# An attention and gated feed-forward layer: moving copies, splits and norms between VectorE and ScalarE

### What is the reference?

```python
# x: (2, 512, 512) f32; 32 query heads and 8 key/value heads of size 16
x = x + layernorm(attn(layernorm(x)))        # rope, causal softmax, out @ Wo.T
x = x + layernorm(ffn(layernorm(x)))

def ffn(x):                                  # w_gate, w_up: (1376, 512), w_down: (512, 1376)
    xf = x / 128
    inter = silu(xf @ w_gate.T) * (xf @ w_up.T)
    inter_q = trunc(clip(inter * 128, -128, 127)).astype(int8)
    down = inter_q @ w_down.T
    return trunc(clip(down * 128, -128, 127)).astype(int8)
```

### Which lines change?

TensorE's list has both products `W` of half 0 right after the transposes `O` of half 1, then two filler matmuls (`X`), then the transposes `OT` of half 1. VectorE no longer splits `wd1` ahead of the norm of half 0, nor `wd2` after chunk 0; ScalarE rounds both between the Silu steps and VectorE makes their low parts after chunks 0 and 1. ScalarE copies part 0 of `oT` of both halves. On ScalarE the pieces `gu03` and `gu10` stand behind the first copy of maxima, and `gu11` moves to the end of pair 0.

```diff
@@ -91,15 +91,16 @@
         ATTENTION += [("SM", j, i, u) if u < NPAIR * PU else ("S", j, i)]
         ATTENTION += [("V", 0, i)] * (j == 2 and i < TB) + [("T", j + 1)] * (i == T_AFTER)
 ATTENTION += [("S", 3, i) for i in range(3)] + [("O", 0), ("S", 3, 3), ("V", 1, 0), ("S", 3, 4), ("S", 3, 5)]
-ATTENTION += [("V", 1, 1), ("V", 1, 2), ("V", 1, 3), ("OT", 0), ("O", 1), ("W", 0, 0), ("OT", 1), ("W", 0, 1)]
+ATTENTION += [("V", 1, 1), ("V", 1, 2), ("V", 1, 3), ("OT", 0), ("O", 1), ("W", 0, 0), ("W", 0, 1), ("X", 2), ("OT", 1)]
 
 
 GU_EARLY, GU_LATE = [[f"gu{c}{k}" for c in cs for k in range(KD)] for cs in ((0, 1), (2, 3))]
 GU_MID = GU_LATE[0:2]
+WD_ALONG = ("wd1", "wd2")
 WD_SPLIT = [f"wd{i}" for i in range(len(WD_CUT) - 1)]
 
-BETWEEN = {(0, 1): "gu11", (1, 1): "gu12", (2, 0): "gu13"}
-SCALAR = [("T", 0)]
+BETWEEN = {(0, 1): "gu10", (0, 5): "gu11", (1, 1): "gu12", (2, 0): "gu13"}
+SCALAR = [("T", 0), ("H", "gu03")]
 for j in range(NPAIR):
     for i in range(SU):
         SCALAR += [("E", j, i)] + ([("H", BETWEEN[j, i])] if (j, i) in BETWEEN else [])
@@ -425,19 +426,17 @@
             high("gu01")
             high("gu02")
             copy_qT(2)
-            high("gu03")
             act.wait_ge(v_psum, 1)
             act.wait_ge(first_rstd, 1)
             for t in range(TB):
                 act.activation(vone[:, t, :, 0:HD], ps[:, V_BANK, t * P:(t + 1) * P].rearrange("p (g d) -> p g d", d=HD),
                                ACT.Copy, scale=rstd[:, t:t + 1]).then_inc(v_copied, 1)
             copy_qT(3)
-            high("gu10")
-
-            def copy_oT():
-                act.wait_ge(ot_psum, 2)
-                dst, src = oT_parts(1, 0)
-                act.activation(dst, src, ACT.Copy).then_inc(ot_copied[1], 1)
+
+            def copy_oT(half):
+                act.wait_ge(ot_psum, half + 1)
+                dst, src = oT_parts(half, 0)
+                act.activation(dst, src, ACT.Copy).then_inc(ot_copied[half], 1)
 
             for step in SCALAR:
                 if step[0] == "H":
@@ -459,9 +458,10 @@
                     act.wait_ge(pv_psum, TB * (half + 1))
                     act.activation(pv_sb[half][:, :], bank(PV_BANK), ACT.Copy).then_inc(pv_copied, 1)
 
+            copy_oT(0)
             for name in GU_LATE[2:KD]:
                 high(name)
-            copy_oT()
+            copy_oT(1)
             act.preload_act_table(ACT.Sqrt)
             for name in GU_LATE[KD:KD + 2]:
                 high(name)
@@ -491,6 +491,8 @@
                                scale=gate_scale[:, 0:1]).then_inc(silu_done, 1)
                 if c >= 1:
                     copy_qT2(c - 1)
+                if c < len(WD_ALONG):
+                    high(WD_ALONG[c])
             act.preload_act_table(ACT.Sqrt)
             copy_qT2(len(CHUNKS) - 1)
             for i, cols in enumerate(WIDE):
@@ -632,10 +634,8 @@
             for name in GU_MID:
                 split(name)
             for half in range(2):
-                for name in (("wd0", "wd1"), ("wd3",))[half]:
-                    split(name)
+                split(("wd0", "wd3")[half])
                 if half:
-                    copy_oT(0, 0)
                     copy_oT(0, 1)
                 t4 = bank(O_BANK[half]).rearrange("p (b e d) -> p b e d", b=TB, d=2 * HD)
                 dve.wait_ge(pvt_psum, half + 1)
@@ -706,8 +706,8 @@
                     dve.wait_ge(dve_step, after)
                     dve.tensor_copy(q_int[:, CH0[c] + cols.start:CH0[c] + cols.stop],
                                     f["q"][:, cols]).then_inc(interq_ready, 1)
-                if c == 0:
-                    split("wd2")
+                if c < len(WD_ALONG):
+                    low(WD_ALONG[c])
 
             for i, cols in enumerate(WIDE):
                 dve.wait_ge(down_psum, i + 1)
@@ -946,6 +946,8 @@
                     o_transposes(step[1])
                 elif step[0] == "W":
                     output(*step[1:])
+                elif step[0] == "X":
+                    keep_warm(step[1])
                 else:
                     half = step[1]
```

### What does the profiler show before the change?

How to read it: one execution, slowest core, us unless ns; L and a number is a source line. 1 busy time by engine, 2 the same in 40 slices (tenths; PEclk the granted TensorE clock), 3 DMA queues, 4 the chain that set the end, 5 groups by cost and what they waited for, 6 DMA issues and landing times.

```text
span 94.3 us, 1481 instructions; the slowest of 8 cores (90.9 to 94.3 us)
## 1 busy us (share of the span) xinstructions
PE 81.3 (86%) x529; PEld 61.9 (66%) x529; DVE 71.6 (76%) x169; ACT 48.4 (51%) x90; POOL 27.9 (30%) x43
## 2 busy tenths in 40 slices
PE   4999999998999599999999439997999999997300
PEld 1336898997785476734644337763999999997200
DVE  4761989977769588999999991449999997361790
ACT  5003545439999699985883801912682222263310
POOL 7902099300538989999200000000000000000000
PEclk9999999999999999999999965589999999999996
DMA  2989999998999999960000000000000000000003
GB/s 54 242 219 296 341 301 335 318 356 287 354 344 341 338 358 306 357 246 0 0 0 0 0 0 0 7 0 0 0 0 0 0 0 7 0 0 0 0 0 115
DMA packets 2599, 13.02 MB, mean 138 GB/s; under 512 B 288, under 2 KB 800, under 8 KB 1696
## 3 DMA queue, kind: packets, MB, share of 16 engines
q1 hardware_dynamic: 2448, 12.80, 42.4%
q10 hardware_dynamic: 144, 0.13, 0.4%
HBM read 12.66 MB, written 0.26 MB: 137 GB/s over the span
## 4 chain that ended last, share of the span: by engine, by line
PE 53%; DVE 24%; ACT 9%; DMA 7%; issue 2%; SPq 2%; DVEq 0%
PE ps L978 16%; PE ps L746 9%; DMA x<-x 7%; PE ps L908 7%; PE ps L994 6%; DVE wdl L620 5%; ACT guh L391 4%; PE ps L868 3%; DVE wdh L624 3%; PE ps L838 2%; DVE gul L620 2%; ACT qT L405 2%; PE ps L741 2%; DVE guh_mid L624 2%; PE ps L773 2%
## 5 line engine op out<-in xcount | busy, mean ns | idle before, releaser
L360 POOL TENSOR_TENSOR gul<-gu_raw,guh 128x256 fp32r<-128x256 f32 x24 | 17.9, 779 | 10.1 <-ACT guh L391 9.2
L603 DVE TENSOR_REDUCE mx<-ps 128x1 f32<-128x512 f32 (+3 forms) x24 | 13.3, 596 | 3.4 <-PE ps L846 3.3
L455 ACT ACTIVATE probs<-ps 128x384 f32<-128x384 f32 (+1 forms) x24 | 11.4, 532 | 3.3 <-PE ps L874 3.1
L868 PE MATMUL ps<-qT,kT 128*128 128x256 f32 (+2 forms) x32 | 10.9, 393 | 1.1 <-ACT qT L449 1.1
L789 PE MATMUL ps<-warm 128*128 128x512 bf16 x30 | 9.8, 494 | 1.3 <-POOL warm L325 1.3
L838 PE MATMUL ps<-kT,qT 128*128 128x512 f32 (+2 forms) x24 | 9.0, 396 | 0.3 <-ACT qT L405 0.2
L868 PEld LDWEIGHTS ps<-qT,kT 128*128 128x128 f32 x32 | 5.4, 190 | 4.5 <-ACT probs L455 2.3
L789 PEld LDWEIGHTS ps<-warm 128*128 128x128 bf16 x30 | 3.6, 122 | 6.5 <-issue 3.8
L908 PE MATMUL ps<-wo_raw,oT 128*128 128x256 f32 x16 | 6.5, 576 | 1.5 <-DVE oT L630 1.5
L978 PE MATMUL ps<-gul,x2h 128*128 128x384 f32 (+2 forms) x32 | 7.6, 319 | 0.0
L391 ACT ACTIVATE guh<-gu_raw 128x768 fp32r<-128x768 f32 x8 | 6.7, 843 | 0.0
(11 more groups left out here) (114 smaller groups left out, 185.3 us busy)
## 6 DMA issues: line engine op xcount, KB each, us to landing
gu_raw<-gu SPq DMA_DIRECT2D x2, 1536.0 KB, 16.2
wd_raw<-wd SPq DMA_DIRECT2D x1, 2816.0 KB, 15.9
gu_raw<-gu SPq DMA_DIRECT2D x1, 1408.0 KB, 24.3
x<-x SPq DMA_DIRECT2D x4, 256.0 KB, 4.7
wq<-wq SPq DMA_DIRECT2D x1, 1024.0 KB, 9.5
wo_raw<-wo SPq DMA_DIRECT2D x1, 1024.0 KB, 20.4
gu_raw<-gu SPq DMA_DIRECT2D x1, 1024.0 KB, 27.4
wk<-wk SPq DMA_DIRECT2D x1, 256.0 KB, 5.8
```

Of the source, the lines that this page charges most:

```text
L360: ins = pool.tensor_tensor(lo[:, cols], raw[:, cols], hi[:, cols], ALU.subtract)
L455: act.activation(probs[half][:, 2 * pair + e, o:end], ps[:, S_BANK[n % len(S_BANK)], 0:end - o], ACT.Exp, scale=float(SCALE)).then_inc(exp ...
L603: dve.tensor_reduce(mx[j][:, qb, heads[0]:heads[-1] + 1], bank(max_bank(u))[:, 0:(qb + 1) * P * len(heads)].rearrange("p (e n) -> p e n", ...
L868: pe.matmul(dst, kT[:, j, e, kb * P:(kb + 1) * P], src, start=(kb < TB - 1), stop=False, skip_group_check=True)
```

### How long did it take before?

| what | value |
|---|---|
| timed runs, median (lowest to highest) | 95.72 us (94.42 to 95.76) |
| the profiled execution: its time, its span | 96.21 us, 94.3 us |
| spans of the other cores in that execution | 90.9 to 92.5 us |
| busy share of the span: TensorE, VectorE, ScalarE, GpSimd | 86%, 76%, 51%, 30% |
| chain that ended last, by engine | TensorE 53%, VectorE 24%, ScalarE 9%, DMA 7% |
| one ScalarE copy of a 768-column gate piece (L391), mean of 8 | 843 ns |

### Faster or slower?

Change in run time: -4.7%.

The changed kernel takes 91.02 us (median of 4 runs, 90.70 to 91.28) where the kernel before takes 95.38 us (4 runs in all): a ratio of 0.9529, 95% interval 0.9466 to 0.9592. The profiled execution took 90.70 us; its spans are 88.3 to 88.7 us on all eight cores, where they were 90.9 to 94.3.

A forecast was written before the change was run, and what follows sets the result against it. The prediction took VectorE to bound the end of the attention. From a full-clock core's span, 91.1 - 1.8 (there) - 0.25 (front) is 89.05, plus 1.9 between span and time makes 90.95; forecast 91.0 us, range 89.7 to 92.9.

The forecast's parts named there:

- VectorE, not TensorE, bound the end of the attention: Between the last products with the values and the first with Wo, TensorE waits for VectorE, delayed by the split of wd1.
- 1.8 us at full clock there: End of the attention on a core at full clock: last W ends at about 57.9 us instead of 59.7, saving 1.8.
- The clock as the larger term: Behind the value products: core 3 at half clock took 94.3 us against 91.1; filled waits should keep most cores at 2.4 GHz.
- About 0.25 us at the front: First maxima: TensorE's 1.07 us wait goes, ScalarE carries one more 0.84 us piece in pair 0; about 0.25 us gained.
- Rounding wd1 and wd2 between the Silus costs nothing: Feed-forward part: the rounding falls into ScalarE's waits of 1.5 to 2 us while TensorE is busy without a gap; no change.
- The sum: Whole kernel: 91.1 - 1.8 - 0.25 is 89.05, plus 1.9 us between span and time makes 90.95; forecast 91.0 us.

### Why was the prediction right, and which of its terms were off?

The main cause of the way from 95.38 to 91.02 us is the split of wd1, 2.66 us of VectorE's time that stood ahead of the norm of half 0 (49.27 to 51.93 us on core 3 before). TensorE had ended the products with the values and waited behind it, and while it waited some cores' clock fell to 1.2 GHz. With that split alone put back on VectorE the changed kernel took 96.11 us instead of 91.02; about 1.0 of these 5.1 us is a last store that landed later, the rest is the wait and the clock. With the two down-weight rounds moved alone, the end of the attention went from 8.68 us at full clock to 6.39, and no core fell.

**VectorE, not TensorE, bound the end of the attention.** Right. In the changed kernel TensorE's first product with Wo follows the transposes of half 1 without a wait; before, it waited 1.49 us there for VectorE's copy.

**1.8 us at full clock there.** The prediction added up the end of the attention in the old and in the new order and took the difference. It was 1.64. The difference hides two terms of opposite sign: the move of wd1 brought 2.29 (8.68 to 6.39), and the rest of the change at that place gave 0.65 back (6.39 to 7.04): leaving the two filler matmuls out measured 0.43 of it, and the remaining 0.22 belongs to the new order of the second W ahead of the transposes of half 1 together with the copies of oT, which no run took apart. Both schedules behind the 1.8 were also too short, and the difference hid it: on core 2 before, the first product with Wo starts 4.39 us ahead of the end of the last one, where the prediction had 4.03; after, the products with Wo end 6.58 us behind those with the values, where it had 6.1.

**The clock as the larger term.** The prediction put the half clock of the slowest core above the order of the work. The mechanism is right, the size is not. Filler matmuls in the two waits of the kernel before, with VectorE as late as ever, kept all eight cores at 2.4 GHz and took the median from 95.63 to 93.35 us; by the ratio it is 1.3 us (0.2 to 2.5). The prediction read 3.2 us off one execution (94.3 less 91.1), of which the end of the attention has 2.8; the half clock there went from 55.0 to 61.8 us, where the prediction had 63 as its end. The order of the work brought 2.2 us, so the clock is not shown to be the larger term. In the change the fillers are not what holds the clock: without them it held too. The Trainium skill, TensorE: Matmul & The Clock Gate, section "What's actually happening", says that the default state is throttled and that activity releases the throttle; the trace agrees on one core, with 1.40 of 4 us of work around the fall to 0.50 before, and 3.78 of 4 and a clock of 1.00 after. Five cores with the same waits kept 1.00, and why those did is open.

**About 0.25 us at the front.** Two of ScalarE's roundings of gate weights were moved behind its first copy of maxima, and a third one to the end of the first pair of heads. This term was mis-sized by more than half: it measured 0.56 in the trace (23.12 to 22.56 from the first transposes of maxima to the copy of the second products with the values), and with these three pieces alone put back that stretch was 23.13 again and the time 91.82 us. The prediction took TensorE's wait of 1.07 us as the gain and a whole piece of 0.84 us as its price, and had ScalarE without idle time in the 10 us behind. ScalarE did wait there, ahead of its first exp (core 3 before):

```profile
32.35 1.25 ACT L455 ACTIVATE probs<-ps 128x512 f32<-128x512 f32 x2 [0.78 <-PE ps L874]
```

The time to take was ScalarE's. With two pieces out of the way its first copy of maxima came 1.45 us sooner behind the transposes; one of the pieces went into that wait and cost 0.13; the extra piece at the end of the first pair cost 0.73 from start to start, less than its duration of 0.84. That leaves 0.6.

**Rounding wd1 and wd2 between the Silus costs nothing.** Right: from the norm's statistics to the last down products it is 24.36 us before and 24.34 after. It is close, though: each round takes 1.48 us (the prediction had 1.7), and the second fills a wait that was 1.50 us long before. The Trainium skill, Perfetto Trace Analysis, section "Optimizing Scalar/DVE Operations", says that offloading work to ScalarE may make sense where VectorE is saturated; the trace agrees for this place, where ScalarE waited 1.5 to 2.4 us between Silus.

**The sum.** That 91.0 was met to 0.02 us is partly luck. The sum starts from the span of a core that kept its clock, 91.1 + 1.9 = 93.0 us, so the size of the clock term does not enter it; the kernel before with its clock held took 93.35, which is 0.35 more. The order took off 2.3 us from there (93.35 to 91.02; 2.2 in the stretches) and not 2.05. The two errors cancel.

### What carries over to other kernels?

Filler work on an engine is free only where nothing behind it in that engine's list is on the chain: look for the first instruction that another engine waits for, and see what stands ahead of it. Where the granted clock falls behind TensorE's waits in the trace, price the clock as well as the wait, on the slowest core and not on the median one, and over several executions; a trace in which only some cores fall shows both prices side by side. When a piece is moved on an engine that sets the pace, take the engine's own start-to-start times and its own waits, not the wait of the engine that it releases.

### What did the runs show of the hardware?

Cores with the same waits do not share the same clock: before, all eight had the two waits and worked 0.89 to 1.06 of the 2 us from 52 to 54, and in the profiled execution cores 3, 5 and 7 fell; in another run cores 4 and 6 had the lowest mean clock (0.953).

The store that ScalarE issues last landed 2.7 to 3.9 us after its issue in two kernels, on all eight cores, and 1.8 to 2.2 us in the five others, with the same bytes and queue. On core 0 of the kernel with wd1 and wd2 moved alone, the bytes of both last stores had moved by 88.5 us and the late one landed at about 90.6; in the changed kernel they had moved by 88.0 and it landed at about 88.2. So on this core it is the end of the store that comes late, not its bytes. What delays it was not tried.

VectorE's two operations on eight columns of maxima take 0.17 us each as long as GpSimd is idle, and 0.22 to 0.66 us beside GpSimd's subtractions (core 2 of the kernels before and after), which begin at 27.66 us on core 2 of the changed kernel:

```profile
27.20 0.17 DVE L613 CAST ms<-mx 128x8 fp32r<-128x8 f32 x1
...
30.67 0.52 DVE L613 CAST ms<-mx 128x8 fp32r<-128x8 f32 x1
31.22 0.65 DVE L614 TENSOR_TENSOR ms<-mx,ms 128x8 f32<-128x8 f32 x1
```

That they run at the same time is what the trace shows; that one holds up the other was not isolated.
